# An eight-core transformer layer: order of head loads, statistics, sums and the rotation's rows

### What does this kernel compute?

```python
xn = layernorm(x)                                  # x: (16, 4096, 1024)
# attention-like branch, one rotation G and one code per sequence
h_mean = mean(xn, axis=1)                          # needs every token of the sequence
params = h_mean @ omega_proj_w.T + omega_proj_b    # 2016 values -> antisymmetric omega (64 x 64)
G      = I + omega + omega@omega / 2 + omega@omega@omega / 6
vq_in  = h_mean @ vq_proj_in_w.T + b               # nearest of 256 codes by cosine -> vq_code
branch = rmsnorm(xn + 0.1 * ((xn[..., :64] @ G) @ omega_out_w.T + b)
                    + 0.05 * (vq_code @ vq_proj_out_w.T + b)) * norm_w
# feed-forward branch with binary weights: alpha * sign(w), alpha = mean |w| of a row
ffn    = gelu(xn @ bw1.T + b1) @ bw2.T + b2        # 1024 -> 4096 -> 1024
out    = x + branch + ffn
```

### What does the change do?

Statistics rows (`pring`) get three buffers instead of two once tile 0's and 1's are through; the small tiles that lay over `pbx` move, so that `pbx` can be the third buffer for later groups. Groups 8 to 13 are read in the ramp, 14 to 23 while tiles 0 and 1 are finished, and VectorE adds all of these rows to `acc` where GpSimd did before. Tiles 2 and 3 have five and four groups ahead of their second layer instead of seven and eight, with weight sums, sign sums and `ttr` between them. `mean_rows(0)` stands behind block 4 of tile 3 instead of block 16. Three steps of `chain` and `params` move. From tile 8 on the head loads are split from the x loads; two are issued as the tile begins, and the fifth x load stands ahead of the turning.

```diff
-STAT_1 = (8, 16)
-STAT_PLAIN = {2: (16, 23), 3: (27, 35)}
-STAT_FIRST = {4: {5: 37, 6: 38, 7: 39}, ...
+STAT_RAMP = {8: 8, 11: 9, 14: 10}
+STAT_0 = 11
+STAT_1 = 16
+STAT_PLAIN = {2: (24, 29), 3: (32, 36)}
+STAT_FIRST = {4: {5: 38, 6: 39, 7: 40}, ...
-STAT_SECOND = {2: {0: 23, 2: 24, 6: 25, 9: 26}, 3: {2: 35, 9: 36}, 4: {0: 40, 2: 41, 8: 42, 10: 43},
+STAT_SECOND = {2: {0: 29, 2: 30, 6: 31}, 3: {2: 36, 9: 37}, 4: {1: 41, 6: 42, 9: 43},
-TTR_PLAIN = (0, 8)
-             7: {1: (7, 8), 2: (8, 9), 3: (9, 10), 4: (10, 11), 5: (11, 12), 6: (12, 13), 7: (13, 14)}}
-TTR_SECOND = {3: {0: (8, 9), 1: (9, 10), 5: (10, 11), 6: (11, 12), 7: (12, 13)},
-              6: {3: (0, 1), 5: (1, 2), 6: (2, 3), 7: (3, 5), 9: (5, 7)},
-              7: {0: (14, 16), 1: (16, 17)}}
+             7: {1: (9, 10), 2: (10, 11), 3: (11, 13), 4: (13, 14), 5: (14, 16), 7: (16, 17)}}
+TTR_SECOND = {3: {0: (10, 11), 1: (11, 12), 6: (12, 13)},
+              6: {3: (0, 1), 5: (1, 3), 6: (3, 4), 7: (4, 6), 8: (6, 7), 9: (7, 8), 10: (8, 9)}}
-CHAIN_BEHIND = {5: 0, 7: 1, 8: 2, 9: 3, 11: 4}
-CHAIN_AT = {3: 0, 5: 1, 6: 2, 7: 3, 9: 4}
+CHAIN_BEHIND = {4: 0, 7: 1, 9: 2, 11: 3, 12: 4}
+CHAIN_AT = {3: 0, 5: 1, 7: 2, 9: 3, 10: 4}
...
     # pslot, SyncE's prep_load
-        e = g if g < 3 else g % 2
+        e = g if g < 3 else (g - 8) % 3
+        if e == 2 and g >= STAT_PLAIN[2][1]:
+            return pbx[:, :]
...
-            elif g >= 10:
-                sy.wait_ge(acc_done, g - 1)
+            elif g >= 11:
+                sy.wait_ge(acc_done, g - 2)
...
     # SyncE's ring_load: the head's load becomes head_load
-            if t < Z0:
-                k = 4 * t + j
+        def head_load(t, j):
+            k = 4 * t + j
+            if k >= 2:
+                sy.wait_ge(pe_lie, ZN[((k - 2) // 4, (k - 2) % 4)] + 1)
+            else:
                 sy.wait_ge(st_xh, 16 * Z0)
-                if k >= 2:
-                    sy.wait_ge(pe_lie, ZN[((k - 2) // 4, (k - 2) % 4)] + 1)
...
+                sy.wait_ge(dve_mb, 2)
...
     # SyncE, weights and ramp
-            if i == 50:
-                prep_upto(9)
+            if i == 38:
+                prep_upto(10)
+            if i == 58:
+                prep_upto(11)
...
     # SyncE, tiles 8 to 15
+            head_load(late, 0)
+            head_load(late, 1)
             if t > Z0:
                 ring_load(*blocks[2])
             ring_load(*blocks[3])
+            if not nxt:
+                head_load(late, 2)
+            ring_load(*blocks[4])
             if nxt:
                 turn(t + 1, 0)
                 xb_load(t + 1, 2)
                 turn(t + 1, 1)
                 xb_load(t + 1, 3)
-            ring_load(*blocks[4])
-            if nxt:
                 turn(t + 1, 2)
                 turn(t + 1, 3)
-            for n in range(5, 8):
-                ring_load(*blocks[n])
+                ring_load(*blocks[5])
+                head_load(late, 2)
+                ring_load(*blocks[6])
+                head_load(late, 3)
+            else:
+                head_load(late, 3)
+                ring_load(*blocks[5])
+                ring_load(*blocks[6])
+            ring_load(*blocks[7])
...
     # TensorE, tile 3
-                if t == 3 and m == 16:
+                if t == 3 and m == 4:
                     mean_rows(0)
...
     # VectorE: ramp, end of tiles 0 and 1, tiles 2 and 3
         for kp in range(16):
             w2abs(kp)
+            if kp in STAT_RAMP:
+                stat(STAT_RAMP[kp])
+        for g in range(STAT_0, STAT_0 + 3):
+            stat(g)
...
         for u in range(8):
             ev(7 + u)
-            stats(STAT_1[0] + u)
-            if 1 <= u < 5:
-                sign_sum(1, u - 1)
+            stat(STAT_1 + u)
+            if u < 4:
+                sign_sum(1, u)
...
-        stats_and_sum(STAT_PLAIN[2][0], STAT_PLAIN[2][0] + 3)
+        stat(24)
+        for p in range(4):
+            weight_sum(1, p)
+        stat(25)
...
-        for i in range(*TTR_PLAIN):
-            ttr(0, i)
-        stats_and_sum(32, STAT_PLAIN[3][1])
+        stat(32)
+        weight_sum(4, 0)
+        ttr(0, 0)
+        weight_sum(4, 1)
+        ttr(0, 1)
+        stat(33)
...
     # VectorE, second layer of tiles 4 and 7
-                if x == 2:
+                if x == 0:
                     params(t // 6)
```

More of the change, by code:

```diff
@@ L29 @@
 NP = 8
-STAT_1 = (8, 16)
-STAT_PLAIN = {2: (16, 23), 3: (27, 35)}
-STAT_FIRST = {4: {5: 37, 6: 38, 7: 39}, 5: {1: 44, 2: 45, 3: 46, 4: 47, 5: 48, 6: 49, 7: 50},
+STAT_RAMP = {8: 8, 11: 9, 14: 10}
+STAT_0 = 11
+STAT_1 = 16
+STAT_PLAIN = {2: (24, 29), 3: (32, 36)}
+STAT_FIRST = {4: {5: 38, 6: 39, 7: 40}, 5: {1: 44, 2: 45, 3: 46, 4: 47, 5: 48, 6: 49, 7: 50},
               6: {1: 57, 2: 58, 3: 59, 4: 60, 5: 61, 6: 62, 7: 63}}
-STAT_SECOND = {2: {0: 23, 2: 24, 6: 25, 9: 26}, 3: {2: 35, 9: 36}, 4: {0: 40, 2: 41, 8: 42, 10: 43},
+STAT_SECOND = {2: {0: 29, 2: 30, 6: 31}, 3: {2: 36, 9: 37}, 4: {1: 41, 6: 42, 9: 43},
                5: {0: 51, 2: 52, 5: 53, 6: 54, 7: 55, 9: 56}}
-TTR_PLAIN = (0, 8)
 TTR_FIRST = {4: {1: (13, 14), 2: (14, 15), 3: (15, 16), 4: (16, 17)},
-             7: {1: (7, 8), 2: (8, 9), 3: (9, 10), 4: (10, 11), 5: (11, 12), 6: (12, 13), 7: (13, 14)}}
-TTR_SECOND = {3: {0: (8, 9), 1: (9, 10), 5: (10, 11), 6: (11, 12), 7: (12, 13)},
-              6: {3: (0, 1), 5: (1, 2), 6: (2, 3), 7: (3, 5), 9: (5, 7)},
-              7: {0: (14, 16), 1: (16, 17)}}
+             7: {1: (9, 10), 2: (10, 11), 3: (11, 13), 4: (13, 14), 5: (14, 16), 7: (16, 17)}}
+TTR_SECOND = {3: {0: (10, 11), 1: (11, 12), 6: (12, 13)},
+              6: {3: (0, 1), 5: (1, 3), 6: (3, 4), 7: (4, 6), 8: (6, 7), 9: (7, 8), 10: (8, 9)}}
 CHAIN_IN = (4, 7)
-CHAIN_BEHIND = {5: 0, 7: 1, 8: 2, 9: 3, 11: 4}
-CHAIN_AT = {3: 0, 5: 1, 6: 2, 7: 3, 9: 4}
+CHAIN_BEHIND = {4: 0, 7: 1, 9: 2, 11: 3, 12: 4}
+CHAIN_AT = {3: 0, 5: 1, 7: 2, 9: 3, 10: 4}
 TR_AT = {4: (0, 1), 5: (2,), 6: (3,)}
@@ L251, in build_program @@
     preb = [over(misc, "preb0", [128, D], F32, 0), pbx]
-    rowS = over(pbx, "rowS", [1, VQN], F32, 0)
-    rev = over(pbx, "rev_s", [1, VQN], F32, 1024)
-    mk = over(pbx, "mk_s", [OD, OD], F32, 2048)
+    rowS = over(am_reg, "rowS", [1, VQN], F32, 6144)
+    rev = over(am_reg, "rev_s", [1, VQN], F32, 7168)
+    mk = over(xhd, "mk_s", [OD, OD], F32, 0)
+    cbq = over(am_reg, "cbq", [128, 64], F32, 4096)
     km1 = over(junk8, "km1", [128, 65], F32, 0)
@@ L420, in p_landed @@
             return ld_q[g - 3], 16
-        return (ld_p[g], 16) if g < 3 else (ld_p[g % 2], 16 * ((g - 8) // 2 + 2))
+        return (ld_p[g], 16) if g < 3 else (ld_p[(g - 8) % 3], 16 * ((g - 8) // 3 + 2))
     def sync_prog(sy):
         def prep_load(g):
-            if 8 <= g < 10:
+            if 8 <= g < 11:
                 sy.wait_ge(acc_done, 8)
-            elif g >= 10:
-                sy.wait_ge(acc_done, g - 1)
+            elif g >= 11:
+                sy.wait_ge(acc_done, g - 2)
             sy.dma_start(out=pslot(g), in_=x_h[128 * g: 128 * (g + 1), :]).then_inc(p_landed(g)[0], 16)
@@ L482, in ring_load @@
                          in_=x_h[512 * t + 128 * j: 512 * t + 128 * (j + 1), :]).then_inc(ld_x[n % 3], 16)
-            if t < Z0:
-                k = 4 * t + j
+        def head_load(t, j):
[3 more added lines that the diff above has]
+            else:
                 sy.wait_ge(st_xh, 16 * Z0)
-                if k >= 2:
-                    sy.wait_ge(pe_lie, ZN[((k - 2) // 4, (k - 2) % 4)] + 1)
-                sy.dma_start(out=xhd[0:64, 128 * (k % 2): 128 * (k % 2 + 1)],
-                             in_=xhs_h[64 * t: 64 * (t + 1), 128 * j: 128 * (j + 1)]).then_inc(ld_xh[k % 2], 16)
+                sy.wait_ge(dve_mb, 2)
+            sy.dma_start(out=xhd[0:64, 128 * (k % 2): 128 * (k % 2 + 1)],
+                         in_=xhs_h[64 * t: 64 * (t + 1), 128 * j: 128 * (j + 1)]).then_inc(ld_xh[k % 2], 16)
         issued["op"] = 0
@@ L528, in sync_prog @@
             w_load(i)
-            if i == 50:
-                prep_upto(9)
+            if i == 38:
+                prep_upto(10)
+            if i == 58:
+                prep_upto(11)
         xb_load(2, 0)
         xb_load(2, 1)
+        prep_upto(STAT_1 - 1)
         for u in range(8):
-            prep_upto(STAT_1[0] + u + 1)
+            prep_upto(STAT_1 + u + 2)
             if u < 4:
@@ L545, in sync_prog @@
                 sy.dma_start(out=mk[:, :], in_=mk_h[:, :]).then_inc(ld_late, 16)
-            if t in STAT_PLAIN:
                 for g in range(*STAT_PLAIN[t]):
-                    if t == 3 and g == 32:
-                        op_upto(0, TTR_PLAIN[0] + 1)
-                        for i in range(*TTR_PLAIN):
-                            op_upto(0, i + 1)
-                    prep_upto(g + 1)
+                    prep_upto(g + 2)
+            if t == 3:
+                op_upto(0, 1)
+                prep_upto(34)
+                for i in range(10):
+                    op_upto(0, i + 2)
```

(92 more changed lines are left out.)

### What did one profiled run look like?

One profiled execution on the slowest core, in us unless ns is written; L12 is line 12 of the kernel. 1 busy time (PEld: TensorE's weight loads), 2 busy tenths in 40 slices (PEclk: granted clock), 3 DMA queues, 4 the chain that ended last, 5 costly groups with the idle time before them and its releaser, 6 DMA issues.

```text
span 1972.1 us, 32067 instructions; the slowest of 8 cores (1950.4 to 1972.1 us)
## 1 busy us (share of the span) xinstructions
PE 1734.9 (88%) x10447; PEld 1087.9 (55%) x10447; DVE 1270.1 (64%) x1759; ACT 809.7 (41%) x1330; POOL 865.3 (44%) x692
## 2 busy tenths in 40 slices
PE   6999995996995997999798998988989898898887
PEld 4554452442572664849366483755837466393663
DVE  7475657865774557667456665757666676665756
ACT  5872132041260340616136273552725446273551
POOL 5600861620353477800014535445364454635545
PEclk9999997998998898999899898989989999898989
DMA  8674432436332243162413726546274462635524
GB/s 281 196 214 160 118 121 65 113 113 166 114 87 70 76 113 114 55 188 81 139 49 92 144 71 138 116 119 140 55 156 114 123 132 85 136 85 136 113 58 94
DMA packets 126700, 233.62 MB, mean 118 GB/s; under 512 B 69717, under 2 KB 69926, under 8 KB 126538
## 3 DMA queue, kind: packets, MB, share of 16 engines
q1 hardware_dynamic: 102922, 163.79, 29.1%
q0 software_dynamic: 23616, 67.79, 16.1%
HBM read 150.27 MB, written 66.58 MB: 110 GB/s over the span
## 4 chain that ended last, share of the span: by engine, by line
PE 48%; DVE 11%; POOL 10%; DMA 10%; issue 7%; DVEq 7%; ACT 4%; SPq 2%; ACTq 1%; POOLq 0%
PE K L980 23%; PE K L906 13%; PE K L883 5%; DMA pring<-x 3%; DMA xhd<-xhs 3%; POOL pring L684 3%; DVEq L1438 2%; PE K L1180 2%; SPq L470 2%; DMA wreg<-opwz 2%; DVEq L1222 1%; ACT g L1916 1%; POOL acc L687 1%; POOL stt L605 1%; POOL pring L648 1%
## 5 line engine op out<-in xcount | busy, mean ns | idle before, releaser
L1916 ACT ACTIVATE g<-K,b1c_s,alpha 128x256 bf16<-128x256 f32 x768 | 372.1, 567 | 453.7 <-DVE K L1346 334.6
L906 PE MATMUL K<-s2T,g 128*128 128x512 fp8e4 x1792 | 415.4, 388 | 50.6 <-DVE p1s L1487 39.9
L906 PEld LDWEIGHTS K<-s2T,g 128*128 128x128 bf16 x1792 | 178.4, 100 | 263.1 <-issue 71.1
L980 PE MATMUL K<-xn_a,s1T 128*128 128x256 bf16 x2304 | 280.0, 278 | 4.6 <-ACT u3s L1926 4.6
L980 PEld LDWEIGHTS K<-xn_a,s1T 128*128 128x128 fp8e4 x2304 | 254.6, 114 | 16.7 <-issue 7.5
L980 PE MATMUL K<-tb,sa 128*128 128x256 bf16 x1536 | 195.4, 282 | 47.3 <-DVE p1f L1340 47.3
L906 PE MATMUL K<-t,g 128*128 128x512 fp8e4 x896 | 209.9, 389 | 8.7 <-DVE g L1402 5.0
L980 PEld LDWEIGHTS K<-tb,sa 128*128 128x128 fp8e4 x1536 | 153.5, 101 | 73.3 <-issue 52.9
L883 PE MATMUL K<-xn_a,s1T 128*128 128x512 bf16 x768 | 171.1, 379 | 3.3 <-ACT s1T L1813 2.7
L1824 ACT ACTIVATE g<-K,b1c_s,alpha 128x512 bf16<-128x512 f32 x128 | 98.5, 775 | 158.3 <-PE K L883 149.7
L605 POOL TENSOR_TENSOR stt<-ve,konst 128x1 f32<-128x1 f32 x64 | 62.0, 969 | 226.2 <-DVE ve L1227 225.7
(11 more groups left out here) (255 smaller groups left out, 2634.6 us busy)
## 6 DMA issues: line engine op xcount, KB each, us to landing
pring<-x SPq DMA_DIRECT2D x102, 512.0 KB, 4.2
xbr<-x SPq DMA_DIRECT2D x56, 512.0 KB, 5.8
out<-pring POOLq DMA_DIRECT2D x43, 512.0 KB, 5.4
wreg<-w2t SPq DMA_DIRECT2D x32, 512.0 KB, 4.5
wreg<-opwz SPq DMA_DIRECT2D x32, 512.0 KB
acc<-x SPq DMA_DIRECT2D x21, 512.0 KB, 4.8
out<-acc POOLq DMA_DIRECT2D x20, 512.0 KB, 5.4
wreg<-w1t SPq DMA_DIRECT2D x16, 512.0 KB, 7.6
```

Source lines behind the costliest of these rows:

```text
L906: mm = t_.matmul(bank[:, :], left(k), right(k), start=(first and k == 0), stop=(k == 15), skip_group_check=True)
L980: mm = t_.matmul(bank[:, 256 * a: 256 * a + 256], left, right, start=(kind in (1, 2, 5) and a == 0 and c == 0), stop=(c == 3), skip_group_ ...
L1916: ins = s.activation(g0[:, 512 * m + cols_from: 512 * m + cols_from + 256], k[:, 256 * a: 256 * a + 256], AF.Gelu, bias=b1c[:, m: m + 1], ...
```

### How long did it take before?

| | |
|---|---|
| median of 3 runs | 1972.3 us (1966.82 to 1973.52) |
| profiled execution | 1973.72 us, span of its slowest core 1972.1 us |
| spans of the 8 cores | 1950.4 to 1972.1 us |
| TensorE matmul (PE) busy | 1734.9 us, 88% |
| VectorE (DVE) busy | 1270.1 us, 64% |
| ScalarE (ACT) busy | 809.7 us, 41% |
| GpSimd (POOL) busy | 865.3 us, 44% |
| mean granted TensorE clock | 0.938 on the slowest core |

### What was expected?

The prediction took TensorE to bound the kernel wherever nothing stops it, with the change acting where something does. Its terms, 45 + 33 + 22 - 8 = 92 us, gave 1880 us, range 1850 to 1930.

### What happened to the run time?

Run time went down by 6.2%.

The changed kernel took 1849.87 us (median of 4 runs) against 1972.08 us (4 runs): ratio 0.9384, 95% interval [0.9366, 0.9402], 122 us less. In some runs the cores of one die or of both show a lower granted clock and take longer; the intervals leave these runs out, a median still holds them and lies up to 1.2 us higher for it, and where two times are given the other two runs were of that kind.

The account below looks back on a forecast made before the run.

Parts of the forecast that it names:

- Head loads: From tile 8 on, heads issued as the tile begins end TensorE's waits and slow clock; two thirds of 67: 45 us.
- Statistics of tiles 2 and 3: Tiles 2 and 3: fewer groups end TensorE's 39.9 us waits for VectorE's first second-layer copy; 30 us, 3 for clock.
- Parameters and last row load of the rotation: Chain making the rotation: both prepared earlier, though later steps move too; 22 us gained of 32.8 us of TensorE waits.
- The ramp: Before the second tile's end VectorE handles eight more groups, with more x loads beside weight loads; 8 us lost.
- The strongest way to the other side: In-order SyncE loads delay eight tiles 5 us each, VectorE's groups stall the ramp 40 us: 1990 us; slower 0.03.

### Why the direction was right and the size too small

The main cause of the measured 122 us is the order of SyncE's one queue. Before the change TensorE, and VectorE ahead of it, stood still for single loads that were issued behind the next tile's transposing DMAs. Two partial kernels show it. With the load order of tiles 8 to 15 changed alone the kernel took 1932.7 instead of 1972.5 us. With six loads of tiles 4 and 7 put ahead of the transposing DMAs alone it took 1930 to 1933 instead of 1972.9. Together that is 81 of the 122 us. The rest comes from tiles 2 and 3, which gave 53.5 us, less 15.9 that the ramp (tiles 0 and 1) lost. Before the change VectorE waited 20.1 us for x loads in tile 2, and 17.6 for x and 10.8 for row blocks in tile 3, where x rows had two buffers. After it hardly any such wait is left there. No kernel changed the third buffer, the number of groups or the loads alone, so which of them did it is not shown.

The four forecast parts and one that was not forecast came out as follows.

- Head loads (64 columns of a tile eight before, which TensorE needs from tile 8 on; now issued as the tile begins), forecast 45 us: measured 39.9 alone and 38.3 in the trace of the whole change. The mechanism and the discount were right: in one late tile a wait of 9.5 us went and 5.0 us of waits for VectorE came in its place, while the faster clock gave 2.2. With the fifth x load put back behind the transposing DMAs the kernel took some 9 us more, so the fifth x is about a quarter of this part.
- Statistics of tiles 2 and 3 (fewer groups there, with other sums between them), forecast 33 us: measured 26.8 + 26.7 = 53.5. This is the step that was sized wrong most. The forecast credited 30 us of the 39.9 us that TensorE stood in two waits for VectorE, and gave no reason for the discount. All of it came back: VectorE was ready before TensorE in both tiles. Behind the waits stood more: smaller waits of tile 3 (3.0 us for VectorE's next result, 1.9 for the sum of the means) and the clock, as 16 matmuls after the two waits took 5.22 and 5.74 us, and after a wait of 2.7 us 5.30, where the same took 3.62. The forecast took 3 us for all of that. That sums stand between the statistics, which it gave as part of the cause, does nothing that shows: with all statistics first the kernel took 1851.4 us.
- Parameters and last row load of the rotation, forecast 22 of 32.8 us: tiles 4 and 7 gave 23.7 + 16.9 = 40.6. The step named the wrong cause for the parameters. It put the gain down to their being prepared earlier, less what later steps of the chain cost; with all these places as before the kernel took 1847.6 us, no more than the whole change. VectorE had been late because it waited 8.8 us in tile 4 for an x and 13.9 us in tile 7 for a row block, both issued behind the transposing DMAs. (In tile 7 the load and the instructions that use it were moved together.) The size was wrong too: all 32.8 us came back, and the clock with them, as 16 matmuls behind the three waits took 6.53, 6.44 and 6.38 us where others took 3.62; against it stands a new wait of 3.6 us in tile 4. The Trainium skill, "TensorE: Matmul & The Clock Gate", section "Architectural detail: the array is 16× 32×32, not 1× 128×128", says that the queues of ScalarE and VectorE are strictly in order; the trace agrees, as the parameters needed nothing of that x and still were finished 12.0 us after the start of VectorE's instruction for `u2s` ahead of it, against 1.2 us in the changed kernel with the old places, where VectorE waited for nothing there.
- The ramp, forecast as a loss of 8 us: it lost 15.9. Three x loads in a row stood ahead of a weight block, for which ScalarE waited 5.7 us and TensorE 4.2 behind it, and six added groups of statistics made the second layer's scales late, 4.5 us. With the x loads issued one by one the first wait shrank to 0.9 us and the second grew to 7.1, and only 1.8 us came back: VectorE's added work is most of what holds the ramp's end.
- Tiles 5 and 6 gave 7.1 us that the forecast left out. In tile 5 two waits of TensorE for VectorE's outputs, of 3.7 and 7.3 us, became one of 6.4. Which part of the change did this was not tried.
- The strongest way to the other side did not come: a load that waits for its buffer ahead of the transposing DMAs cost nothing that shows, and the late tiles are 5.5 us shorter each. Its own sum was off as well: 5 us in each of eight tiles and 40 us in the ramp, with nothing won, are 80 us and 2052 us, not the 1990 that it named.

The sum of the parts: 53.5 + 40.6 + 7.1 + 38.3 - 15.9 - 0.2 = 123.4 us, the difference of the two profiled spans. That the forecast came as near as 30 us is luck in part: it gave the chain's part 22 us for a cause that did nothing for the parameters, and the ramp lost twice what it said, which hid some of the gains that it left out elsewhere.

### What carries over to other kernels?

When an engine waits for a small load, look at what its queue issued just ahead of it and at which of those needed to be first; moving the load cost nothing that shows, and two sets of such moves gave some 40 us each here. When an engine is late with a result, look into its own idle time before blaming its work or the place of the instruction: in tile 4 the wait that mattered stood just ahead, at statistics for another sequence. Discount a removed wait where the next results come no earlier than before (9.5 us gave 6.7), and not where they are ready: in tiles 2 and 3 all 39.9 us came back, and the clock with them.

### What did the hardware show?

A head load of 16 KB took about as long as one of 512 KB. Size and median us from issue to landing, before the change, from 1170 to 1240 us:

```profile
pring<-x SPq DMA_DIRECT2D x3, 512.0 KB, 4.6
...
xhd<-xhs SPq DMA_DIRECT2D x4, 16.0 KB, 4.3
```

All 32 head loads before the change, from issue to landing:

```profile
DMA to landing us min/median/max: 3.1/4.4/9.4
```

After it, with two of four issued as the tile begins:

```profile
DMA to landing us min/median/max: 1.8/3.8/6.5
```

One of those before, issued within 6 us behind two transposing DMAs and three x loads of 512 KB, took 9.2 us. The Trainium skill, "DMA: Bandwidth & Descriptors", section "Latency and other measured facts", gives some 0.8 us as the least time of a round trip to memory for a tiny transfer; here the smallest was 1.8 us, so no head came near it. How much of the 9.2 us is due to each of the transfers ahead, or to GpSimd's stores beside them, was not measured.
